# Turning the blocks of three passes on VectorE instead of TensorE, and spreading the weight folding

**Trace summary.** The page is one execution under the profiler, slowest core; times in us unless marked ns, Lnnn a source line. Parts: engine busy times, 40 slices in busy tenths (PEclk is TensorE's granted clock), DMA queues, the critical chain, the costliest instruction groups (busy, mean ns, idle before and its releaser), DMA issues.

```text
span 444.8 us, 11662 instructions
## 1 busy us (share of the span) xinstructions
PE 426.6 (96%) x5208; PEld 303.8 (68%) x5208; DVE 290.8 (65%) x271; ACT 95.1 (21%) x223; POOL 242.5 (55%) x260
## 2 busy tenths in 40 slices
PE   3789999889999999999999999999999999999997
PEld 1258998657677777776777667777667789975442
DVE  0037777697777877778877877777778888860000
ACT  1222223130220060300300423013105022202122
POOL 5777777777777777777777777777700000000000
PEclk9879999999999999999999999999999999999999
DMA  6897111111111111111111111111100000000000
GB/s 190 302 310 250 29 28 31 29 28 28 27 27 28 28 28 30 28 28 29 28 27 27 27 29 30 27 30 27 28 9 0 4 3 3 3 3 2 0 0 0
DMA packets 13300, 19.83 MB, mean 45 GB/s; under 512 B 6114, under 2 KB 6962, under 8 KB 13251
## 3 DMA queue, kind: packets, MB, share of 16 engines
q0 software_dynamic: 8192, 8.40, 9.5%
q1 hardware_dynamic: 4514, 9.64, 6.4%
q10 hardware_dynamic: 544, 1.05, 0.7%
HBM read 19.07 MB, written 0.00 MB: 43 GB/s over the span
## 4 chain that ended last, share of the span: by engine, by line
PE 95%; ACT 2%; DMA 1%; DVE 1%; issue 1%; ACTq 0%
PE t_ps L369 52%; PE acc L387 26%; PE t_ps L416 9%; PE tp L344 5%; PE tp L349 3%; DMA pij<-w_dram 1%; ACT xt L500 1%; DVE prod L476 1%; ACT w_eff L500 1%; PE t_ps L445 0%; DVE b_fold L485 0%; DVE w1t_sb L482 0%; ACTq L212 0%; ACT kres L500 0%; ACTq L496 0%
## 5 line engine op out<-in xcount | busy, mean ns | idle before, releaser
L476 DVE TENSOR_TENSOR prod<-t_ps,xt 128x1024 f32<-128x1024 f32 (+1 forms) x248 | 270.7, 1149 | 95.9 <-PE t_ps L369 91.4
L327 POOL DMA_INDIRECT gathered<-tbl_dram,idx x256 | 242.3, 947 | 81.0 <-issue 77.1
L369 PE MATMUL t_ps<-xt,kres 64*128 64x256 f32 (+1 forms) x2480 | 237.3, 342 | 4.9 <-ACT xt L500 3.8
L369 PEld LDWEIGHTS t_ps<-xt,kres 64*128 64x128 f32 x2480 | 198.0, 189 | 41.2 <-issue 16.9
L387 PE MATMUL acc<-prod,sel 128*32 128x256 f32 (+1 forms) x2480 | 120.7, 339 | 0.0
L387 PEld LDWEIGHTS acc<-prod,sel 128*32 128x32 f32 x2480 | 69.6, 110 | 39.9 <-DVE prod L476 8.6
L500 ACT ACTIVATE xt<-tp 128x512 f32<-128x512 f32 (+2 forms) x44 | 21.2, 481 | 175.9 <-PE tp L344 175.8
L500 ACT ACTIVATE mixed<-xt 64x256 f32<-64x256 f32 (+2 forms) x140 | 55.3, 395 | 1.7
L500 ACT ACTIVATE pij<-acc 128x256 f32<-128x256 f32 (+1 forms) x20 | 6.8, 342 | 109.3 <-PE acc L387 109.3
L416 PE MATMUL t_ps<-pij,w_eff 128*128 128x512 f32 x64 | 28.0, 595 | 0.0
L344 PEld LDWEIGHTS tp<-ident,gathered 128*128 128x128 f32 x128 | 13.7, 141 | 20.7 <-issue 11.6
(11 more groups left out here) (10 smaller groups left out, 5.7 us busy)
## 6 DMA issues: line engine op xcount, KB each, us to landing
kres<-kres_dram SPq DMA_DIRECT2D x9, 768.0 KB, 5.9
gathered<-tbl_dram,idx POOLq DMA_INDIRECT x256, 2.5
pij<-w_pair_dram ACTq DMA_DIRECT2D x1, 512.0 KB, 4.1
pij<-w_dram ACTq DMA_DIRECT2D x1, 512.0 KB, 5.2
kres<-kres_dram SPq DMA_DIRECT2D x2, 256.0 KB, 5.6
kres<-kres_dram SPq DMA_DIRECT2D x1, 512.0 KB
w1t_sb<-w1t_dram SPq DMA_DIRECT2D x1, 512.0 KB
w_sb<-w_dram SPq DMA_DIRECT2D x1, 512.0 KB
```

Source lines behind the costliest of these rows:

```text
L327: pool.indirect_dma_start(out=gathered[b % GSLOTS][:, t, DIM * half:DIM * (half + 1)], out_offset=None, in_=tables[f], in_offset=bass.Indi ...
L369: mm = pe.matmul(t_ps[:, i % TBUFS, h, s * rows:(s + 1) * rows], kres[64 * h:64 * h + 64, (first + s) * P:(first + s + 1) * P], xt[64 * h: ...
L476: last = nc.vector.tensor_tensor(to[:, :, s:s + at, :], t[:, :, s:s + at, :], factors(i, s, at), ALU.mult)
```

**Timings so far.**

| what | before |
|---|---|
| median time of 3 runs (lowest to highest) | 445.7 us (444.75 to 446.79) |
| the profiled execution: its time, its span | 446.58 us, 444.8 us |
| TensorE matmul busy | 426.6 us, 96% of the span |
| VectorE busy | 290.8 us, 65% |
| ScalarE busy | 95.1 us, 21% |
| GpSimd busy | 242.5 us, 55%, all of it in the first three quarters |
| TensorE in the chain that ended last | 95% |
| `tp` from `gathered` (line 344): matmuls | 128, 24.1 us busy |
| TensorE idle, 0 to 20, 20 to 40, 60 to 120, 120 to 420 us | 9.0, 3.5, 2.7, 0.0 us |
| granted clock, 0 to 20, 20 to 40, from 40 us on | 0.95, 0.79, 0.99 to 1.00 of full speed |
| DMA, 180 to 270 us: share of the 16 engines taken by the gathers' queue | 13.9%, for 73 gathers |

**Reference program.**

```
e = jnp.stack([tbl_0[ids[:, 0]], ..., tbl_31[ids[:, 31]]], axis=1)      # 1024 x 32 x 64
rows, cols = np.triu_indices(32, k=1)
p, q = e[:, rows, :], e[:, cols, :]
pij = jnp.einsum('bpe,dpe,bpd->bp', p, kernel, q)                      # kernel: 64 x 496 x 64
z = pij @ W.T + b                                                      # 256
h = jnp.concatenate([z, dense_ctx], axis=1)                            # 256 + 16
h = jnp.maximum(h @ W_top1 + b_top1, 0.0)                              # 512
h = jnp.maximum(h @ W_top2 + b_top2, 0.0)                              # 256
y = h @ W_top3
```

**Modification.** The 48 blocks of the third to fifth pass no longer go through `tp`. VectorE transposes each within squares of 32 by 32 (`turn`), placed in front of a macro's product; SyncE then writes the block to a buffer in HBM in four stores (`move_out`, runs of 32 numbers, 128 B) and loads it into `xt` with the squares in their places (`move_in`), one block behind the stores. Four slots in SBUF and in HBM (`YSLOTS`) are used in turn: a turn waits until the stores of the block four before have left the slot. The products wait for the load itself instead of ScalarE's copy, and GpSimd's buffers are freed by the turn. Of the folding, parts 2 and 3 ("w") now come after block 4 and block 5, where they were in front of blocks 3 and 5. Six products of the identity with itself, 128 columns each, are made before the first part of the folding. ScalarE's mixed operands of the first pass are made one macro ahead instead of six. The loads of `dense_t` now stand between the moves in SyncE's order.

```diff
@@ -130,9 +130,13 @@
+TURNED = 2 * BLOCKS
 SINGLES = 8
-EVENTS = [("w", 0), ("x", (0,)), ("w", 1), ("x", (1,)), ("x", (2,)), ("w", 2), ("x", (3,)), ("x", (4,)), ("w", 3)]
-EVENTS += [("x", (b,)) for b in range(5, SINGLES)] + [("x", (b, b + 1)) for b in range(SINGLES, NB, 2)]
+EVENTS = [("w", 0), ("x", (0,)), ("w", 1), ("x", (1,)), ("x", (2,)), ("x", (3,)), ("x", (4,)), ("w", 2), ("x", (5,)),
+          ("w", 3), ("x", (6,)), ("x", (7,))]
+EVENTS += [("x", (b, b + 1)) for b in range(SINGLES, TURNED, 2)]
 EVENT_OF = {b: e for e, (kind, bs) in enumerate(EVENTS) if kind == "x" for b in bs}
 FOLDED = max(e for e, (kind, _) in enumerate(EVENTS) if kind != "x") + 1
@@ -141,7 +145,16 @@
     return max(i for i in range(NM) if MACROS[i][0] == p)
+YSLOTS = 4
+def slot_count(b, each):
+    return each * sum(1 for i in range(TURNED, b + 1) if i % YSLOTS == b % YSLOTS)
 def event_places():
     lead, each = 5.5, 1.25
@@ -154,33 +167,38 @@
     def due(e):
         return lands[EVENTS[e][1][-1]] if EVENTS[e][0] == "x" else 0
-    def free(e, i):
-        p = None if EVENTS[e][0] != "x" else XT_AFTER[EVENTS[e][1][0] // BLOCKS]
-        return p is None or last_macro(p) < i
+    turns, turn = {}, TURNED
     for i in range(NM):
-        while e < len(EVENTS) and e <= EVENT_OF[needs(i)]:
+        ahead = needs(min(i + 6, NM - 1))
+        while turn < NB and (turn <= ahead or (lands[turn] + 1 <= now and len(turns.get(i, ())) < 1)):
+            turns.setdefault(i, []).append(turn)
+            now = max(now, lands[turn])
+            turn += 1
+        while e < len(EVENTS) and e <= EVENT_OF.get(needs(i), -1):
             before.setdefault(i, []).append(e)
             now = max(now, due(e)) + 1.5
             e += 1
         now += 0.86
         if i in SUMS_BEHIND:
-            if e < len(EVENTS) and due(e) <= now and free(e, i):
+            if e < len(EVENTS) and due(e) <= now:
                 pre.setdefault(i, []).append(e)
                 now += 0.6
                 e += 1
             now += 0.43 * len(GROUPS[SUMS_BEHIND[i]]) + 0.28
-            if e < len(EVENTS) and due(e) <= now and free(e, i):
+            if e < len(EVENTS) and due(e) <= now:
                 post.setdefault(i, []).append(e)
                 now += 0.6
                 e += 1
-    assert e == len(EVENTS)
-    return before, pre, post
-EVENTS_BEFORE, EVENTS_PRE, EVENTS_POST = event_places()
-PLACE = {e: i for i, es in EVENTS_BEFORE.items() for e in es}
-PLACE |= {e: i + 1 for at in (EVENTS_PRE, EVENTS_POST) for i, es in at.items() for e in es}
+    assert e == len(EVENTS) and turn == NB
+    return before, pre, post, turns
+EVENTS_BEFORE, EVENTS_PRE, EVENTS_POST, TURNS_BEFORE = event_places()
+PLACE = {EVENTS[e][1][-1]: i for i, es in EVENTS_BEFORE.items() for e in es if EVENTS[e][0] == "x"}
+PLACE |= {EVENTS[e][1][-1]: i + 1 for at in (EVENTS_PRE, EVENTS_POST) for i, es in at.items() for e in es}
+PLACE |= {b: i + 5 for i, bs in TURNS_BEFORE.items() for b in bs}
+TURN_OF = {b: n for n, b in enumerate(range(TURNED, NB))}
 MIX_USES = []
@@ -191,7 +209,7 @@
         MIX_USES.append((p, w, uses[0], uses[-1]))
 MIX_AT = {}
 for n, (p, w, first, _) in enumerate(MIX_USES):
-    at = max(first - 6, PLACE[EVENT_OF[p * BLOCKS + 4 * w + 3]], MIX_USES[n - 2][3] + 1 if n > 1 else 0)
+    at = max(first - (6 if p else 1), PLACE[p * BLOCKS + 4 * w + 3], MIX_USES[n - 2][3] + 1 if n > 1 else 0)
     assert at <= first
     MIX_AT.setdefault(at, []).append(n)
@@ -201,13 +219,14 @@
 K_CHUNK_OF = {s: c for c, (a, b) in enumerate(K_CHUNKS) for s in range(a, b)}
 K_HELD = {c: c - 2 for c in range(2, 2 + GSLOTS)}
-WARM_UPS = 0
+WARM_UPS = {0: 6}
 FOLD_BIAS_AT = 40
 TOWER_LOADS = 3
-def build(nc, dense_t, ids, tables, w_pair, b_pair, w1, w1t, b1, w2, b2, w3, kres_in, ident_in, sel_in, out):
+def build(nc, dense_t, ids, tables, w_pair, b_pair, w1, w1t, b1, w2, b2, w3, kres_in, ident_in, sel_in, squares, out):
     ctx = ExitStack()
     with ctx:
         def sb(name, shape, dt=F32):
@@ -302,12 +325,42 @@
             for g in range(4):
                 row = C_OUT + FREE_ROWS * g
                 sp.dma_start(free_rows(w_eff, g), w1[row:row + FREE_ROWS, :]).then_inc(w_eff_in, 16)
-            for p in range(NPASS):
+            def move_out(b):
+                k = tiles_in(b)
+                sp.wait_ge(turned_ready, TURN_OF[b] + 1)
+                if b - YSLOTS >= TURNED:
+                    sp.wait_ge(moved[b % YSLOTS], slot_count(b - YSLOTS, 16))
+                for q in range(4):
+                    sp.dma_start(squares[b % YSLOTS, :, :, 0:k, q, :].rearrange("k r t c -> r t k c"),
+                                 turned[32 * q:32 * q + 32, b % YSLOTS, 0:k, :].rearrange("r t (k c) -> r t k c", k=4),
+                                 ).then_inc(out_moved[b % YSLOTS], 16)
+            def move_in(b):
+                p, n = b // BLOCKS, b % BLOCKS
+                if XT_AFTER[p] is not None and n == 0:
+                    sp.wait_ge(prod_ready, last_macro(XT_AFTER[p]) + 1)
+                sp.wait_ge(out_moved[b % YSLOTS], slot_count(b, 64))
+                sp.dma_start(xt[:, n, XT_AT[p]:XT_AT[p] + PASS_ROWS[p]],
+                             squares[b % YSLOTS, :, :, 0:tiles_in(b), :, :].rearrange("k r t q c -> (k r) (t q c)"),
+                             ).then_inc(moved[b % YSLOTS], 16)
+            def load_dense(p):
                 sp.wait_ge(pij_ready, QUARTERS * (p + 1))
                 rows = slice(PASS_AT[p], PASS_AT[p] + PASS_ROWS[p])
                 for g in range(4):
                     sp.dma_start(free_rows(pij, g)[:, rows],
                                  dense_t[FREE_ROWS * g:FREE_ROWS * (g + 1), rows]).then_inc(dense_in[p], 16)
+            for b in range(TURNED, NB):
+                move_out(b)
+                if b > TURNED:
+                    move_in(b - 1)
+                if (b - 1) % BLOCKS == BLOCKS - 1:
+                    load_dense((b - 1) // BLOCKS - 1)
+            move_in(NB - 1)
+            for p in range(NPASS - 2, NPASS):
+                load_dense(p)
             sp.wait_ge(act_done, HALVES * (4 + 2 + 1))
             sp.dma_start(out, y_sb).then_inc(out_done, 16)
             sp.wait_ge(out_done, 16)
@@ -319,8 +372,10 @@
                 p, n = b // BLOCKS, b % BLOCKS
                 if (p, n) == (1, 0):
                     pool.wait_ge(idx_rest_in, 16)
-                if b >= GSLOTS:
+                if GSLOTS <= b < GSLOTS + TURNED:
                     pool.wait_ge(tp_filled, EVENT_OF[b - GSLOTS] + 1)
+                elif b >= GSLOTS + TURNED:
+                    pool.wait_ge(turned_ready, TURN_OF[b - GSLOTS] + 1)
                 for t in range(tiles_in(b)):
                     for half in range(2):
                         f = 2 * n + half
@@ -334,6 +389,8 @@
         def _(pe):
             def event(e):
                 kind, what = EVENTS[e]
+                for _ in range(WARM_UPS.get(e, 0)):
+                    pe.matmul(acc[:, 0:P], ident[:], ident[:], start=True, stop=True)
                 if e:
                     pe.wait_ge(tp_stored, e)
                 if kind == "x":
@@ -358,9 +415,13 @@
                 while seen["k"] < K_CHUNK_OF[first + k - 1]:
                     seen["k"] += 1
                     pe.wait_ge(k_in[seen["k"]], 16)
-                if seen["x"] < needs(i):
-                    seen["x"] = needs(i)
-                    pe.wait_ge(tp_stored, EVENT_OF[needs(i)] + 1)
+                while seen["x"] < needs(i):
+                    seen["x"] += 1
+                    b = seen["x"]
+                    if b >= TURNED:
+                        pe.wait_ge(moved[b % YSLOTS], slot_count(b, 16))
+                    elif b == min(needs(i), TURNED - 1):
+                        pe.wait_ge(tp_stored, EVENT_OF[b] + 1)
                 if i >= TBUFS:
                     pe.wait_ge(prod_ready, i - TBUFS + 1)
                 for s in range(k):
@@ -390,8 +451,6 @@
                 mm.then_inc(summed, 1)
             pe.wait_ge(ident_loaded, 16)
-            for _ in range(WARM_UPS):
-                pe.matmul(acc[:, 0:P], ident[:], ident[:], start=True, stop=True)
             for i in range(NM):
                 for e in EVENTS_BEFORE.get(i, ()):
                     event(e)
@@ -486,7 +545,18 @@
                 dve.wait_ge(bias_steps, 2)
                 nc.vector.tensor_tensor(b_eff[:], b_fold[:], b1_sb[:], ALU.add).then_inc(bias_steps, 1)
+            def turn(b):
+                dve.wait_ge(block_in[b % GSLOTS], landed(b))
+                if b - YSLOTS >= TURNED:
+                    dve.wait_ge(out_moved[b % YSLOTS], slot_count(b - YSLOTS, 64))
+                k = tiles_in(b)
+                nc.vector.transpose(turned[:, b % YSLOTS, 0:k, :].rearrange("p t n -> p (t n)"),
+                                    gathered[b % GSLOTS][:, 0:k, :].rearrange("p t n -> p (t n)"),
+                                    ).then_inc(turned_ready, 1)
             for i in range(NM):
```

(17 more changed lines are left out.)

**Predicted.** The prediction took TensorE, without idle time from 120 to 420 us, to bound the kernel. 445.7 us less 12.3 for the tiles and 1.5 for the start gave 431.9, predicted as 432 us, range 427 to 438.

**Outcome.** Run time went down by 2.4%.

The changed kernel takes 435.13 us (median of 4 runs, 433.74 to 435.83), the kernel before 445.89 us in the same comparison. The ratio is 0.9756, 95% interval 0.9723 to 0.9790: 10.8 us faster. The profiled execution has a span of 433.1 us, against 444.8 us.

A forecast was written before the change was run, and what follows sets the result against it.

The forecast's parts named there:

- TensorE sets the time from 120 us on, so what leaves it comes off the end: From 120 to 420 us TensorE has no idle time, so work taken off it comes straight off the time.
- 80 tiles are worth 12.3 us, at 0.58 us for four in a row and 0.37 us for two: On TensorE, 16 events of four tiles give 9.3 us, eight of two in the last pass 3.0 us.
- VectorE takes the turns without loss: VectorE's 48 turns, 14 us in all, fit its 36.3 us idle in front of the products; no loss counted.
- No other limit appears: Detour through HBM estimated at 1.4 us of all engines a block, against 5.0 us of gathering; nothing charged.
- The start gives 1.5 us of the 3.7 us: A 3.09 us folding part and 0.61 us copy move behind the first product at 21.92 us; 1.5 us counted.
- the gathers of the second pass would hold back an earlier TensorE: Second-pass gathers come every 1.25 us whatever TensorE does; the 64th lands at about 86 us, near where TensorE wants it.
- the moved part must still be done: The folding part moved behind the first product still needs doing, a reason for counting 1.5 of 3.7 us.
- The warm-up: At the start, the warm-up may quicken the first folding part; no size of its own given.
- The way to slower: HBM detour: small stores over four times the expected cost, 6 us a block, would end near 455 us; slower chance 0.07.

**Why the prediction was right, and where it was off.**

The kernel became 10.8 us faster (445.89 to 435.13 us, ratio 0.9756) because 80 block tiles no longer take TensorE's time in a stretch where TensorE was never idle: they gave 12.1 us, of which a new wait took 1.3 us back, and the new start gave less than 1 us. The prediction was 432 us, 13.8 us faster than the 445.7 it started from, with a range of 427 to 438 us. The main cause was right and the gain about 3 us too large.

- **TensorE sets the time from 120 us on, so what leaves it comes off the end.** Right. Between the last group of four tiles that TensorE turns for the second pass, near 119 us, and the first product of the tower, the kernel before took 277.01 us and the changed one 266.20 us. With only the last two of the three passes turned by VectorE, 48 tiles instead of 80, the same stretch took 269.37 us, and the kernel 438.51 us.
- **80 tiles are worth 12.3 us, at 0.58 us for four in a row and 0.37 us for two.** Right. The stretch got shorter by 10.8 us although 1.3 us of new idle time lies in it: 12.1 us. The 48 tiles were worth 7.64 us, where the same prices give 7.6.
- **VectorE takes the turns without loss.** Right. They came to 18.6 us instead of the estimated 14 (0.43 us for 256 columns, not 0.35), and its idle time in front of the large products, 180 to 400 us, fell from 36.3 to 18.8 us.
- **No other limit appears: the sum charged nothing for the detour.** This step failed. TensorE waits 1.26 us near 181 us for the load of one block (0.9 to 2.0 us in four profiles with all three passes turned and this order of moves). The diff had the reason: SyncE issues a block's load behind the stores of the next block, and these wait for that block's turn. The stores of block 39 were issued by 174.6 us, its load at 179.85, and it was wanted at 180.8. With each load issued right behind its own stores this one went out 3.5 us earlier against the rest of the work and the wait was gone, which shows the cause. The kernel as a whole then took 444.49 us, since SyncE sat out the landing of every block's stores, 3.9 us a block against 2.5 us for gathering one of the fifth pass, and VectorE waited 13.6 us for slots, with TensorE idle for 6.6 us behind it.
- **The start gives 1.5 us of the 3.7 us that a folding part and its copy took in front of the first product.** Too much. The new start alone measured 445.65 against 446.71 us, ratio 0.9987 (0.9970 to 1.0005): by the ratio 0.6 us, give or take 0.8, so that no gain at all is not excluded (the medians lie 1.1 us apart). The step that failed is why only a part of the 3.7 us would remain. It said that the gathers of the second pass would hold back an earlier TensorE. They did not: in the changed kernel's profile the lead is 0.85 us near 61 us and 0.85 us near 119 us, and the 2.7 us of TensorE's idle time between 60 and 120 us, none of it behind a gather, are there before and after. The lead goes earlier. With the new start alone the first product began 3.37 us ahead, and at 32.8 us nothing was left, because the folding part taken away from its front stood behind it. The prediction's other reason, that the moved part must still be done, was the better guide.
- **The warm-up, six products of the identity ahead of the folding, may quicken the first folding part.** It bought nothing that can be seen. Without the six identity products the kernel took 435.16 us, the same; they push the first folding part back by 1.3 us, leave it about as long (3.50 against 3.75 us) and shorten the second by 1.6 us (1.98 against 3.56). The first product came 0.69 us earlier with them, and TensorE then waited 1.16 us for a gather. The granted clock from 20 to 40 us was 0.88 with them and 0.87 without.
- **The way to slower, stores of 128 B that cost four times a gathered row.** It did not happen. Between 140 and 290 us the queue with these moves takes 24.8% of the 16 engines for 29 blocks, 0.248 x 150 / 29 = 1.28 us of all engines for a block with its load, against an estimated 1.4 us. But the way in which it would have hurt, turns that wait for their slots in VectorE's order and hold back the products, is what cost the kernel with immediate loads its gain. There the wait was SyncE's for each block's stores to land, 74.6 us in all against 0.6 us in the changed kernel, while the 16 DMA engines were 29% busy from 270 to 360 us; whether larger stores would land sooner, no run shows. The 455 us named for this way does not follow from its own terms: 1 us on each of 32 blocks, on top of 431.9 us, is 464 us.

Together: 12.1 - 1.3 + 0.6 = 11.4 us, against 10.8 us (the interval of the ratio is 9.4 to 12.4 us, and the start's 0.6 us is itself uncertain by 0.8). What is left lies within the measurement.

**What to carry to other kernels.**

Where one engine is busy without a gap, price what leaves it by how much sooner its next work starts (four tiles in a row: 0.58 us, not four times the mean of 295 ns for one), and add nothing for what other engines do in their idle time. Then follow each new transfer through the order of the engine that issues it, with the waits that stand in front of it: here both the small loss and the large one (about 9 us, in the experiment) came from SyncE's order, while the 16 DMA engines were 40% busy around the first (170 to 185 us) and 29% around the second (270 to 360 us). A piece of work moved from before a point to behind it makes that point earlier, and by itself nothing else: here a lead of 3.37 us at the first product was gone 11 us later. Look for where it is paid back.

**What was not expected.**

- Issuing nearly became the limit. Four stores and a load of a block of the fifth pass take SyncE 1.80 + 0.43 us, and it went back to back at about 2.4 us a block, just under the 2.5 us of two gathers. A block of 256 columns takes about 2.53 + 0.60 us of SyncE's issuing, against 5.0 us for its gathers.
- The start differs from one profile to the next by more than the new start changed. In profiles that share the new start with its identity products, the event near 119 us begins at 118.49, 118.68, 119.37, 119.55 and 119.93 us, with waits of 0.8 to 2.4 us for the first gathers. With the old start it began at 119.53 and 121.19 us.
